# Edge pass of a two-layer graph network: new order inside a step, and a loop of three-step turns in place of 42 written-out steps

### What is the reference?

```python
h = relu(layernorm(x))
feat_all = einsum('ni,rhid->rnhd', h, conv_weights)          # 8 relations x 3750 x 256
feat_src_e = feat_all[edge_type, src]                         # one row of 256 per edge
feat_dst_e = feat_all[edge_type, dst]
el = sum(feat_src_e * attn_l[edge_type], -1); er = sum(feat_dst_e * attn_r[edge_type], -1)
e = leaky_relu(el + er, 0.2)
ex = exp(e - segment_max(e, dst)[dst])
alpha = ex / segment_sum(ex, dst)[dst]
x = x + segment_sum(alpha[..., None] * feat_src_e, dst).reshape(3750, 256) + h_bias
h = relu(layernorm(x))
...
x = x + layer1(h)      # h @ W_in + b_in, then 3 rounds of segment_sum(h[src], dst) / deg
```

### What was edited?

The call that makes the tables of the further tiles now always runs. All engines run the edge pass as a loop of turns, three steps each, with wait values and offsets computed from the turn's number; the written-out steps are gone. Parts come at the ends of turns, one turn after the turn that completes their nodes (`late_i`); SyncE loads the nodes for a part one turn earlier (`early_i`). Within a step TensorE runs its three quarter sums with the small transposes between them and does `er_of` and both windows last; ScalarE scales the middle quarter one step ahead and the last quarter in the step, and asks for the next gathers of all three quarters at once; VectorE scales the first quarter one step ahead, does both windows after the shift, and selects `er` last. SyncE loads `dst`, `er` and masks for step s+2 at the start of step s, and stores the sums and windows of step s after them. In the feature stage ScalarE instead of GpSimd copies `el` into the rows that are stored.

```diff
         tile_tables(0, CR)
-        tile_tables(CR, CT, 2)
+        tile_tables(CR, CT)
...
+                c.link(dve.tensor_scalar(small[0:1, 36:36 + NC - 1], small[0:1, 44:44 + NC - 1], 1.0,
+                                         small[0:1, 26:27], ALU.add, ALU.min))
+                c.link(dve.memset(late_i[0:1, 0:1], 0))
+                c.link(dve.tensor_copy(late_i[0:1, 1:NC], small[0:1, 36:36 + NC - 1]))
+                c.link(dve.tensor_copy(late_i[0:1, NC:NC + 1], turns_i[0:1, 0:1]))
+                c.link(dve.tensor_tensor(small[0:1, 45:44 + NC - 1], small[0:1, 45:44 + NC - 1],
...
-        def walk(eng, step, part):
-
-            with when(eng, 3):
-                for s in range(SUBS):
-                    step(s // G, s % G, last=(s == SUBS - 1))
-                    if s - 1 in CHUNK_END:
-                        part(CHUNK_END.index(s - 1))
-                part(NC - 1)
-                part(NC)
-            with when(eng, 2):
-                def turn(i):
-                    for j in range(G):
-                        step(i, j)
-
-                for c in range(NC):
-                    chunk(eng, c, turn)
...
+        def walk(eng, step, part, begin):
+
+            def turn(i):
+                for j in range(G):
+                    step(i, j)
+
+            begin()
+            for c in range(NC):
+                chunk(eng, late_i[0:1, c:c + 1], late_i[0:1, c + 1:c + 2], turn)
+                part(c)
+            part(NC)
 
         with nc.Block() as block:
...
-                        act.wait_ge(s_el, q + 1)
+                        act.copy(fout[:, slot, :, F:FE],
+                                 elr[:, b, 0, 2 * cc * H:(2 * cc + 2) * H].rearrange("p (r h) -> p r h", r=2)
+                                 ).then_inc(s_fe, 1)
+                        act.wait_ge(s_fe, 2 * q + 2)
                         act.dma_start(feat_tab[0:PADSRC * R, :].rearrange("(n r) f -> n r f", r=R)[
...
-                def scale(i, j, q):
-                    for u in range(QT):
+                def scale(i, j, q, half):
+                    for u in range(half * QT // 2, (half + 1) * QT // 2):
                         s = j * U + q * QT + u
                         for h in range(H):
                             a = ring[:, s, h * D:(h + 1) * D]
                             ins = act.activation(a, a, ACT.Copy, scale=ring[:, s, F + h:F + h + 1])
-                    ins.then_inc(s_sa, 1)
+                    if half:
+                        ins.then_inc(s_sa, 1)
...
                 def step(i, j, last=False):
-                    act.wait_ge(s_ex, num(i, j, 1, 2))
-                    scale(i, j, 0)
-                    if j:
-                        keep(i, j - 1)
-                        index(i, j - 1, NQT - 1)
-                    scale(i, j, 1)
-                    index(i, j, 0)
-                    for k in range(W2):
-                        window_act(act, window_no(i, j, k), *window_pair(i, j, k), BBS[0])
-                    index(i, j, 1)
+                    nxt = after(i, j, 1)
+                    for half in range(2):
+                        scale(i, j, 2, half)
+                    if not isinstance(i, int):
+                        for q in range(NQT):
+                            index(i, j, q)
                     if not last:
                         act.wait_ge(s_rs, num(i, j, 2, 2))
-                        weigh(*after(i, j, 1))
-                    if j == G - 1:
-                        keep(i, j)
-                        index(i, j, NQT - 1)
+                        weigh(*nxt)
+                    keep(i, j)
+                    for k in range(W2):
+                        if not last:
+                            if k == 0:
+                                act.wait_ge(s_ex, num(*nxt, 1, 2))
+                            scale(*nxt, 1, k)
+                        window_act(act, window_no(i, j, k), *window_pair(i, j, k), BBS[0])
 
...
@@ -1274,16 +1281,10 @@
                     quarter_sum(i, j, 0)
                     if not last:
                         turn_ends(*nxt)
-                        if not (isinstance(i, int) and i * G + j + 2 >= SUBS):
-                            er_of(*then)
                     quarter_sum(i, j, 1)
-                    for k in range(W2):
-                        if k == W2 - 1:
-                            if not last:
-                                turn_carries(*nxt)
-                            old_row(i, j)
-                        w = window_no(i, j, k)
-                        window_pe(pe, w, window_pair(i, j, k)[0], BBS[0], w + 2)
+                    if not last:
+                        turn_carries(*nxt)
+                    old_row(i, j)
                     quarter_sum(i, j, 2)
                     pe.wait_ge(s_rs, num(i, j, 2, 2))
                     settle(pe, i)
@@ -1291,6 +1292,11 @@
                               skip_group_check=True).then_inc(s_grp, 1)
                     if not last:
                         turn_back(*nxt)
+                    if inside(*then):
+                        er_of(*then)
+                    for k in range(W2):
+                        w = window_no(i, j, k)
+                        window_pe(pe, w, window_pair(i, j, k)[0], BBS[0], w + 2)
 
...
@@ -1439,40 +1447,39 @@
 
                 def scale(i, j):
                     dve.wait_ge(s_ex, num(i, j, 1, 2))
-                    tiles = slice(j * U + U - QT, (j + 1) * U)
+                    tiles = slice(j * U, j * U + QT)
                     rows = ring[:, tiles, 0:F].rearrange("p u (h d) -> p u h d", h=H)
                     dve.tensor_tensor(rows, rows, ring[:, tiles, F:FE].unsqueeze(3).to_broadcast([P, QT, H, D]), ALU.mult
                                       ).then_inc(s_sd, 1)
 
                 def step(i, j, last=False):
                     nxt, then = after(i, j, 1), after(i, j, 2)
-                    more = not isinstance(i, int) or i * G + j + 2 < SUBS
                     if not isinstance(i, int):
                         dve.tensor_copy(dcol[:, j:j + 1], dsel[:, bass.ds(num(i, j, 1, 0), 1)]).then_inc(s_dc, 1)
                     if not last:
                         score(*nxt)
                     onehots(i, j, NQT - 1)
-                    if more:
-                        make_turned(*then)
                     if not last:
                         scan(*nxt)
+                    if inside(*then):
+                        make_turned(*then)
                     w = window_no(i, j, 0)
                     los = tile_starts(dve, w, W2)
                     shift_codes(dve, w, los)
-                    scale(i, j)
-                    window_dve(dve, w, window_pair(i, j, 0)[0], 0, los[0])
                     if not last:
                         carry(*nxt)
-                    if more:
-                        select(*then)
-                    window_dve(dve, window_no(i, j, 1), window_pair(i, j, 1)[0], 1, los[1])
-                    if not last:
+                        onehots(*nxt, 0)
                         shift(*nxt, now=(i, j))
-                        onehots(*nxt, 0)
                         onehots(*nxt, 1)
                     else:
                         dve.wait_ge(s_cd, num(*nxt, 1, 1))
                         bring(i, j)
+                    window_dve(dve, w, window_pair(i, j, 0)[0], 0, los[0])
+                    if not last:
+                        scale(*nxt)
+                    window_dve(dve, window_no(i, j, 1), window_pair(i, j, 1)[0], 1, los[1])
+                    if inside(*then):
+                        select(*then)
 
...
-                with when(sp, 3):
-                    at = lambda s: (s // G, s % G)
-                    load_dst(*at(2))
-                    load_er(*at(2))
-                    for s in range(SUBS):
-                        i, j = at(s)
...
+                def turn(i):
+                    for j in range(G):
+                        load_dst(*after(i, j, 2))
+                        load_er(*after(i, j, 2))
+                        load_masks(*after(i, j, 2))
+                        store_group(i, j)
                         store_windows(i, j)
-                        if s + 2 < SUBS:
-                            load_masks(*at(s + 2))
-                        if j == G - 1:
...
-                        sp.wait_ge(s, n * (G * per) + 2 * per)
-                        sp.sem_inc(passed, 1)
+
+                for c in range(NC):
+                    upto = chunk(sp, late_i[0:1, c:c + 1], early_i[0:1, c:c + 1], turn)
+                    load_h(c, upto * (16 * G) + 16 * G)
+                    chunk(sp, early_i[0:1, c:c + 1], late_i[0:1, c + 1:c + 2], turn)
+                    store_part(c)
```

More of the change, by code:

```diff
@@ L185, in gnn_kernel @@
         turns_i = sb("turns_i", [1, 1], I32)
-        cuts_i = sb("cuts_i", [1, NC + 1], I32)
+        late_i, early_i = sb("late_i", [1, NC + 1], I32), sb("early_i", [1, NC], I32)
         thr = sb("thr", [1, SUBS])
@@ L756, in _ @@
```

(186 more changed lines are left out.)

### What does the profiler show before the change?

One profiled execution on the slowest core, in us unless ns is written; L12 is line 12 of the kernel. 1 busy time (PEld: TensorE's weight loads), 2 busy tenths in 40 slices (PEclk: granted clock), 3 DMA queues, 4 the chain that ended last, 5 costly groups with the idle time before them and its releaser, 6 DMA issues. The chain is left out here.

```text
span 2646.1 us, 30357 instructions
## 1 busy us (share of the span) xinstructions
PE 2153.6 (81%) x9258; PEld 1186.3 (45%) x9259; DVE 1405.5 (53%) x3828; ACT 720.1 (27%) x2149; POOL 621.2 (23%) x669
## 2 busy tenths in 40 slices
PE   2358888876777787878777748999989999999999
PEld 1323333334545454545454523444454444644445
DVE  5746666655776666676677628887840101100000
ACT  0223333332544544554455521001000100100000
POOL 3200000007766565656575200000000000000000
PEclk9589999996777878787878878999989999999999
DMA  5043333335444353535454323232222232233332
GB/s 154 7 153 124 119 122 124 121 128 165 134 131 135 104 153 102 155 105 156 114 141 122 78 79 120 78 92 80 83 66 90 80 91 88 79 114 106 112 105 80
DMA packets 249430, 290.33 MB, mean 110 GB/s; under 512 B 53217, under 2 KB 212134, under 8 KB 248998
## 3 DMA queue, kind: packets, MB, share of 16 engines
q1 hardware_dynamic: 195166, 181.12, 22.4%
q0 software_dynamic: 24192, 67.12, 9.6%
q10 hardware_dynamic: 29896, 39.99, 4.3%
HBM read 201.20 MB, written 86.96 MB: 109 GB/s over the span
## 5 line engine op out<-in xcount | busy, mean ns | idle before, releaser
L1902 PE MATMUL PS<-a_sb,y_sb 128*128 128x512 f16 (+2 forms) x4320 | 877.2, 364 | 43.6 <-DVE y_sb L1978 31.1
L1902 PEld LDWEIGHTS PS<-a_sb,y_sb 128*128 128x128 bf16 (+1 forms) x4320 | 408.9, 98 | 511.5 <-issue 71.9
L1078 POOL DMA_INDIRECT work<-feat_tab,idx_ring x504 | 556.1, 1103 | 335.1 <-ACT idx_ring L1136 194.5
L1266 PE MATMUL PS<-work,stg 128*128 128x260 f32 x1008 | 360.1, 520 | 156.5 <-ACT work L1128 124.2
L1266 PEld LDWEIGHTS PS<-work,stg 128*128 128x128 f32 x1008 | 252.2, 259 | 219.1 <-issue 164.9
L244 PE MATMUL PS<-side 128*128 128x512 f16 x940 | 253.9, 395 | 99.5 <-ACT side L252 87.7
L234 DVE TENSOR_SCALAR side<-iota_c,col_t 128x512 f16<-128x512 f16 x940 | 333.2, 354 | 0.0
L1128 ACT ACTIVATE work<-work 128x64 f32<-128x64 f32 x1344 | 328.2, 334 | 0.6 <-issue 0.6
L233 DVE TENSOR_SCALAR side<-iota_c,rel 128x128 f16<-128x128 f16 x940 | 245.7, 261 | 130.9 <-PE PS L244 127.1
L1992 DVE TENSOR_TENSOR mean<-PS,rdeg 128x1024 f32<-128x1024 f32 (+1 forms) x24 | 27.2, 1135 | 416.0 <-PE PS L1902 415.7
L1844 ACT ACTIVATE hT<-mean,bh_c 128x512 f32<-128x512 f32 (+1 forms) x48 | 30.3, 678 | 792.3 <-DVE mean L1996 792.3
(11 more groups left out here) (246 smaller groups left out, 1583.0 us busy)
## 6 DMA issues: line engine op xcount, KB each, us to landing
a_sb<-a_tab SPq DMA_DIRECT2D x126, 640.0 KB, 4.3
feat_tab<-stg ACTq DMA_DIRECT2D x120, 260.0 KB, 2.1
a_tab<-side SPq DMA_DIRECT2D x235, 128.0 KB, 1.7
stg<-dst_tab SPq DMA_DIRECT2D x42, 384.0 KB
work<-feat_tab,idx_ring POOLq DMA_INDIRECT x504, 3.0
h_tab<-outs SPq DMA_DIRECT2D x42, 130.0 KB, 2.2
h_tab<-outs SPq DMA_DIRECT2D x1, 4160.0 KB, 16.0
stg<-h_tab SPq DMA_DIRECT2D x8, 520.0 KB, 3.7
```

What stands on the lines that cost most here:

```text
L1078: pool.indirect_dma_start(out=ring[:, s, 0:FE], out_offset=None, in_=feat_tab[:, :], in_offset=bass.IndirectOffsetOnAxis(ap=idx_ring[:, s: ...
L1266: mm = pe.matmul(PS[:, OUTS[j], 0:EXT], onehot[:, t, :], ring[:, j * U + t, 0:EXT], start=(t == 0), stop=(t == U - 1), skip_group_check=True)
L1902: mm = pe.matmul(SUMS(ug, n)[:, f, :], y_sb[l % 2][0:rows_of, kb, s, f * P:(f + 1) * P], a_sb[0:rows_of, load % SLOTS, kb % KB, 0:n], star ...
```

### What were the times without the change?

| what | value |
|---|---|
| time, median of 3 runs (lowest to highest) | 2646.84 us (2645.53 to 2649.29) |
| the profiled execution: time, span | 2648.11 us, 2646.1 us |
| busy over the span: PE, DVE, ACT, POOL | 2153.6, 1405.5, 720.1, 621.2 us |
| busy in 926 to 992 us (inside the edge pass): PE, DVE, ACT, POOL | 53.34, 44.78, 30.92, 44.25 us of 66; 41 gathers |
| the same in 860 to 926 us, where a part falls | 47.68, 45.41, 34.71, 33.68 us of 66; 32 gathers |

### Faster or slower?

Run time went up by 5.2%.

The changed kernel takes 2780.13 us (median of 9 runs, 2775.99 to 2802.28) against 2646.81 us of the kernel before: a ratio of 1.052, 95% interval 1.049 to 1.054, so 5.2% slower, 133 us.

What follows compares the result with a forecast made beforehand. The prediction took a ring of dependences to bound the edge pass, with no engine full and GpSimd capping the gain. Step 0, turns 14, boundaries 14 and tables 12 added 40 to 2647, giving 2687 us, range 2605 to 2735.

Steps and rivals of the forecast that it cites:

- the step as unchanged: Edge pass: the 1.8 us a step gained by the order is eaten by the dst load's open part; net 0.
- The late load: Edge pass: dst is issued after the previous step's windows are stored; of 6.4 us some 2 us a step lie open.
- What the new order is worth: Edge pass: TensorE's 3.64 us wait goes; GpSimd's gathers cap the gain at 1.8 us a step, 75 us in all.
- The strongest way to the other side: Edge pass: dst lands under TensorE's first two sums, step falls to 16.4 us, total 2612 us; chance of faster 0.35.
- Fourteen turns at 1 us each: Edge pass loop: wait values worked out on the engines cost an estimated 1 us a turn, 14 us.
- Seven boundaries at 2 us: Edge pass: SyncE waits for the part before loading dst again, 2 us each beyond today's cost, 14 us.
- Second tables: Ahead of everything: they repeat the first tables' 13.7 us chain with three quarters of its columns, 12 us.
- Copies of el on ScalarE: Feature stage: they cost nothing, since ScalarE is mostly idle there.

### Why the direction was right and the size wrong

**The main cause.** The changed kernel is 133 us slower because SyncE asks for a step's dst (the destinations of its edges, from which VectorE makes a one-hot) only after it has stored the last window of the step before, and the new order puts the windows at the very end of a step. Moving that one load a step earlier, in the loop and with all else left, takes 231 us off, 2780.1 to 2548.8 us, and makes the kernel 3.7% faster than the one before. Without this load's place the change would have been a gain. That the forecast had the direction right is therefore luck: it counted the step as unchanged and put the whole loss, 40 us, into turns, boundaries and second tables, and with the load moved the kernel carries all of these and is still 97 us faster than before.

**The late load: seen, but its open part was sized far too small; this is the step that failed.** The forecast took 6.4 us from the stores of the windows to the landing of dst, hid some 4.4 us of it under TensorE's last sums and VectorE's selection and scores, and booked 2 us a step, which was to eat the gain of the new order and leave the step at 18.2 us. Measured, VectorE stands 207.1 us in 42 steps, 4.9 us each, and the median step is 23.08 us, against 19.80 us in the kernel before and 16.62 us with the load a step earlier. Three things were missed.

First, nothing covers the load. In one step VectorE had ended the selection at 1100.25 us, the scores at 1100.87 us and the scan at 1104.52 us, and the load was issued only at 1105.06 us, for it comes behind the store of the last window, which TensorE takes up after all its sums and `er_of`; both windows use one bank, so the second starts only when the first is evicted. The terms of the 6.4 us were misread too. The 2.06 us were no cost of two stores but the distance from the start of the first to the end of the second, each issued in 0.34 us; and the 4.3 us came from a view of all transfers of the tile `stg`, while the dst loads alone land after 3.7 us (median, changed kernel).

Second, the wait doesn't stand beside VectorE's work but closes a ring: load, one-hot, carries, shift, er, windows, eviction, store, load, 22.95 us around, so only a faster piece of the ring itself shortens the step.

Third, TensorE's granted clock is lower with the standing: 0.74 over the pass with the late load and 0.87 with the early one, and the same matmuls are busy for 759 us instead of 632 us. In one step of the changed kernel the 24 products of `er_of` took 5.33 us, with a granted clock of 0.50 from 1093 to 1099 us, the lower of the two levels (1.2 GHz); in the next step they took 3.06 us, with 0.91 from 1114.8 to 1118 us. TensorE had stood for the carries for 2.66 us in the one and 2.36 us in the other. The Trainium skill's page "TensorE: Matmul & The Clock Gate", section "HAM oscillation — how this bites in real kernels", tells of a loop that returns to the half clock in each turn because each turn waits for a DMA; the two granted clocks of the pass agree with it, but the second of the two steps shows that here `er_of` isn't at the half clock in every step that waits.

That the order matters was shown from the other side, by a single run: the same late load alone in the old order costs 35 us, although VectorE waits 158.5 us for it, since the old order waited elsewhere at the same places.

**What the new order is worth: right as a bound, its size too small, and not counted.** The forecast said that GpSimd's gathers cap the step at 16.4 us, 75 us in all, and then counted none of it. With the early load the loop's median step is 16.62 us, near that cap. The edge pass is then 139 us shorter than in the kernel before (751 against 890 us), more than the 75, because 18.2 us was one short step: from the median of 19.80 us it is 3.18 us a step, 134 us for 42. (The stretch of 66 us with 41 gathers comes to 19.3 us a step.) The strongest way to the other side, a step at the cap and about 2612 us, was thus the right picture of what the order can do, if 63 us short; what stood in its way was the place of one load.

**Fourteen turns at 1 us each: not borne out.** No row stood behind this price. The changed kernel with its steps written out instead of looped takes 2742.3 us, 38 us less; with the load a step earlier the written-out form takes 2603.0 us, 54 us more than the looped one. There is no fixed price for a turn. With the late load SyncE's own work lies in the ring: from the eviction of a step's last window to the issue of the next dst load it takes 0.94 us (median) in the loop and 0.40 us written out, and 3.1 against 0.9 us at the turns where the nodes of a part are loaded in between, by estimate some 28 us in all (28 steps at 0.54 us and 6 at 2.2 us). With the early load the written-out form is held by GpSimd, whose gathers take 1.302 us against 1.113 us in the loop. The Trainium skill's page "Runtime: NRT & Kernel Launch", section "Instruction fetch mechanics", warns that a taken branch whose target lies outside the fetched window stalls the fetch, one reason why kernels prefer to be written out; no run here separates such a stall from SyncE's other work, and with the early load the looped form is the faster one.

**Seven boundaries at 2 us: not seen by themselves; the end of the pass was missed.** The forecast booked 2 us for each time that SyncE waits for a part before it loads dst again. In the changed kernel that load does go out 13 to 19 us after the last eviction at six places of the pass, but the long steps there take 30.4 to 36.6 us, and the five longest of the kernel before 30.9 to 34.0 us: no clear cost beyond the old one. The forecast had nothing for the stretch behind the last step, and it grew by 22.1 us. SyncE there, in the changed kernel, and the row of VectorE that waits for the last load:

```profile
1643.45 0.41 SPq L1585 DMA_DIRECT2D stg<-h_tab  x1
1656.86 0.40 SPq L1590 DMA_DIRECT2D x_tab<-stg  x1
1662.94 0.37 SPq L1593 DMA_DIRECT2D y_tab<-stg  x1
1665.76 0.40 SPq L1585 DMA_DIRECT2D stg<-h_tab  x1
```
```profile
1669.56 0.18 DVE L1491 TENSOR_SCALAR rden<-stg 128x16 f32<-128x16 f32 x1 [12.72 <-DMA stg<-h_tab]
```

The last two parts fall together at the end, and the nodes of the last one (the second L1585) are loaded only after the stores of the one before; VectorE stands 12.72 us for them. In the kernel before, both loads were issued ahead of those stores: at 1510.18 and 1521.44 us, and the first store at 1525.46 us. With dst loaded early this stretch is as long as with the late load (94 us), so it is a cost of its own; written out it is 85 us, so 9 us of it go with the loop. The rest is read from the trace; no run moved that load.

**Second tables: about right.** 12 us were booked; their chain took 11.1 us and the feature stage began 8.0 us later. **Copies of el on ScalarE: booked at nothing, but the stage grew by 5.0 us,** 433.1 to 438.1 us. The stage takes 438.1 us in all four kernels that have these copies and 433.1 us in both that don't; they are the only edit inside it, but no run put them back alone.

### What carries over to other kernels?

When the order inside a step changes, follow every load to the instruction that releases its issue, not only to the one that uses it: a load that an engine issues only after it has stored the step's last result ties the end of each step to the start of the next, and here nothing was left to cover it (4.9 us of standing a step). A wait seen on an engine says little about its worth: 158 us of waiting for dst cost 35 us in one order (a single run), and 207 us of it cost 231 us in the other. Before a reordering is judged as a loss, move its late loads one step ahead and time it again. And a step's length is taken as the median over the pass: the one step from which the forecast was made, 18.2 us, was among the short ones, with a median of 19.80 us.

### What was not expected of the hardware?

The loop with computed wait values was faster than the same work written out, 2548.8 against 2603.0 us, with the dst load a step earlier in both. The timelines show where: written out, 34 of 486 gathers in the pass take more than 3 us; in the loop none of 488 takes 2.5 us. One such place, from the written-out kernel with the early load:

```profile
1003.07 1.21 DVE L1450 TENSOR_TENSOR work<-work 128x1024 f32<-128x1024 f32 x1
...
1003.58 3.40 POOL L1073 DMA_INDIRECT work<-feat_tab,idx_ring  x1 [0.30 <-issue]
...
1004.21 0.24 DVE L233 TENSOR_SCALAR side<-iota_c,rel 128x128 f16<-128x128 f16 x1
...
1005.65 0.34 DVE L234 TENSOR_SCALAR side<-iota_c,col_t 128x512 f16<-128x512 f16 x1
...
1006.78 0.85 DVE L1379 TENSOR_REDUCE er_sel<-tsel 128x48 f32<-128x384 f32 x1
...
1007.28 0.95 POOL L1073 DMA_INDIRECT work<-feat_tab,idx_ring  x1 [0.30 <-issue]
```

The gather takes 3.40 us beside the scaling and the windows, and ends at 1006.98 us under the reduction behind them (L1379); the next one takes 0.95 us. The Trainium skill's page "SBUF — State Buffer", section "SBUF: two separate sides", says that GpSimd can't write the descriptors of its DMAs while certain operations of VectorE hold the port that the two share; the 3.40 us agree with it, though no run shows the port itself. The same place in the loop:

```profile
1000.43 2.22 POOL L1074 DMA_INDIRECT work<-feat_tab,idx_ring  x1 [0.30 <-issue]
...
1002.19 0.49 DVE L233 TENSOR_SCALAR side<-iota_c,rel 128x128 f16<-128x128 f16 x1
```

In both forms the window operations (L233, L234) follow each other without idle time. But in the loop 54 of the 328 L233 take more than 0.4 us in place of the usual 0.24, and each of the 20 gathers longer than 2 us ends during such a one, as here at 1002.65 us. Written out, none of the 328 is drawn out, 47 gathers take longer than 2 us, up to 5.13 us, and 31 of them end only under L1379. Writing out is not the reason by itself, for the kernel before is written out too and has 47 such L233 and gathers of 1.104 us. What draws out an L233, and whether that lets the gather through, was not tried and stays open.
